# A decoder kernel of four gated layers: the setup's loads in eight transfers, the sums a block ahead, and normalised rows made by ScalarE in two of its stages

## The edit

Four things are changed. `Norm` gets a place (`at`) in wider rooms `stats` and `sm`, so that two blocks' small numbers stand side by side, and a form `on_act`, in which DVE also makes minus the mean (one more small operation), POOL multiplies it by the root, and ACT makes the result as root times row plus that product. The setup loads x and context in eight transfers of 512 KB by turns into rooms of their own, with the constants behind the first two and the weights behind the last; DVE makes the sums of a block before the result of the block before it; PE turns a block's context ahead of its x; `gatew` lies in `kT`. At the end of the second experts four rooms take the four reads, all issued together; DVE only combines and sums, ACT makes the results. In the linear attention `ts4`, `xs4`, `post` and `nrm` have two rooms, `kv` four; ACT makes the results; DVE makes the additions and sums of a block ahead of the residual of the block before; PE turns block b - 2 after the products of block b; the loops over blocks are written out.

```diff
-        stats = sb("stats", [P, 4, 6])
-        sm = sb("sm", [P, 8, 4])
+        stats = sb("stats", [P, 16, 6])
+        sm = sb("sm", [P, 10, 16])
...
+                if self.on_act:
+                    dve.tensor_scalar(sm[:, 8, q], sm[:, 0, q], -0.5, None, ALU.mult)
...
+                pool.tensor_tensor(sm[:, 7, self.q], sm[:, 6, self.q], mhalf[:, 0:self.w], ALU.pow).then_inc(self.rstd, 1)
+                if self.on_act:
+                    pool.wait_ge(self.rstd, 2 * (blk * self.per + j) + 1)
+                    pool.tensor_tensor(sm[:, 9, self.q], sm[:, 8, self.q], sm[:, 7, self.q], ALU.mult).then_inc(self.rstd, 1)
...
+            def result_on_act(self, act, blk, j, outs, tiles):
+
+                act.wait_ge(self.rstd, 2 * (blk * self.per + j) + 2)
+                for t in range(self.w):
+                    ins = act.activation(outs(t), tiles(t), ACT.Identity, bias=self.part(9, t), scale=self.part(7, t))
+                ins.then_inc(self.link, 1)
...
+                    for blk in range(NB):
+                        tiles = slice(blk * 4, blk * 4 + 4)
+                        sp.dma_start(x_tok[:, tiles, :], a["x"].rearrange("(t p) d -> p t d", p=P)[:, tiles, :]).then_inc(x_in[blk], 16)
+                        sp.dma_start(ctx_tok[:, tiles, :], a["ctx"].rearrange("(t p) d -> p t d", p=P)[:, tiles, :]).then_inc(ctx_in[blk], 16)
+                        if blk == 0:
+                            for dst, src in ((cols, "cols"), (gatew, "gatew"), (rep, "rep")):
+                                sp.dma_start(dst[:], a[src]).then_inc(ld_const, 16)
+                            sp.dma_start(bvT[:, :], a["rows"][0:1, :].rearrange("o (k p) -> p (o k)", p=P), allow_slow_non_contiguous=True).then_inc(ld_const, 16)
+                            sp.dma_start(gates[:, :], a["g"].unsqueeze(0).broadcast_to([P, 8])).then_inc(ld_const, 16)
+                            sp.dma_start(small[:, :], a["small"].unsqueeze(0).broadcast_to([P, NSMALL])).then_inc(ld_const, 16)
                     load_att(sp, 0, 0)
...
+                    def statistics(blk):
+                        dve.wait_ge(x_in[blk], 16)
+                        nrm[blk % 2].statistics(dve, blk // 2, 0, lambda t: x_tok[:, blk * 4 + t, :])
+
+                    def result(blk):
+                        if blk >= 2:
+                            dve.wait_ge(turned, turning(blk - 2, "x", 1) + 1)
+                        nrm[blk % 2].result(dve, blk // 2, 0, lambda t: xs4[blk % 2][:, t, :], lambda t: x_tok[:, blk * 4 + t, :])
+
+                    statistics(0)
+                    for blk in range(NB):
+                        if blk + 1 < NB:
+                            statistics(blk + 1)
+                        result(blk)
...
+                    for blk in range(NB):
+                        for u in range(2):
+                            no = turning(blk, "ctx", u)
+                            pe.wait_ge(ctx_in[blk], 16)
+                            wait(pe, kept, no - 7)
+                            transpose_pair(pe, no % 8, ctx_tok[:, blk * 4 + 2 * u:blk * 4 + 2 * u + 2, :]).then_inc(turned, 1)
+                        pe.wait_ge(nrm[blk % 2].link, nrm[blk % 2].done(blk // 2, 0))
+                        for u in range(2):
+                            no = turning(blk, "x", u)
+                            wait(pe, kept, no - 7)
+                            transpose_pair(pe, no % 8, xs4[blk % 2][:, 2 * u:2 * u + 2, :]).then_inc(turned, 1)
...
+            gat = [x[:, i * 4:i * 4 + 4, :] for x in values for i in range(2)]
...
+                        dve.wait_ge(got[blk], 16)
+                        for t in range(4):
+                            i = blk * 4 + t
+                            ins = dve.scalar_tensor_tensor(x_tok[:, i, :], gat[blk][:, t, :], gate(gi), x_tok[:, i, :], ALU.mult, ALU.add)
+                        ins.then_inc(added, 1)
+                        dve.wait_ge(added, blk + 1)
+                        if blk >= 2:
+                            dve.wait_ge(nrm[blk % 2].link, nrm[blk % 2].done(blk // 2 - 1, 0))
+                        nrm[blk % 2].statistics(dve, blk // 2, 0, lambda t: x_tok[:, blk * 4 + t, :])
...
+                        rows = a["yg"][blk * BLK:(blk + 1) * BLK]
+                        sp.dma_start(gat[blk], rows.rearrange("(t p) d -> p t d", p=P)).then_inc(got[blk], 16)
...
+                    def result(blk):
+                        nrm[blk % 2].result_on_act(act, blk // 2, 0, lambda t: normalised(blk, t), lambda t: x_tok[:, blk * 4 + t, :])
+
+                    result(0)
                     for blk in range(NB):
+                        if blk + 1 < NB:
+                            result(blk + 1)
                         norm_T(blk)
...
+            kv = [probT[:, blk] for blk in range(NB)]
...
+            post = [Norm(n + f"post{i}", 1, 4, 4 * i) for i in range(2)]
+            nrm = [Norm(n + f"norm{i}", 1, 4, 8 + 4 * i, on_act=True) for i in range(2)]
+            ts4 = [hbuf[:, i * 1024:(i + 1) * 1024].rearrange("p (t d) -> p t d", t=4) for i in range(2)]
+            xs4 = [hbuf[:, (2 + i) * 1024:(3 + i) * 1024].rearrange("p (t d) -> p t d", t=4) for i in range(2)]
...
+                    own_heads(1)
+                    add_rows(1)
+                    for blk in range(NB):
+                        post[blk % 2].power(pool, blk // 2, 0)
+                        if blk:
+                            nrm[(blk - 1) % 2].power(pool, (blk - 1) // 2, 0)
+                        if blk + 2 < NB:
+                            own_heads(blk + 2)
+                            add_rows(blk + 2)
+                    nrm[(NB - 1) % 2].power(pool, (NB - 1) // 2, 0)
...
+                    def turned(blk):
+                        nrm[blk % 2].result_on_act(act, blk // 2, 0, lambda t: xs4[blk % 2][:, t, :], x_of(blk))
                         for u in range(2):
                             act.wait_ge(n_full, blk * 2 + (u + 1))
                             store_T(act, xnT, 7 - u, blk, u).then_inc(xT_in, 1)
...
+                        if blk >= 2:
+                            turned(blk - 2)
+                    turned(NB - 2)
+                    turned(NB - 1)
...
+                    def outputs(blk):
+                        ts = ts4[blk % 2]
+                        dve.wait_ge(pre, blk * 2 + 1)
                         for u in range(2):
                             dve.wait_ge(o_full, blk * 2 + (u + 1))
                             for t in range(2):
                                 i = 2 * u + t
-                                ins = dve.scalar_tensor_tensor(ts4[:, i, :], ps[:, 2 + u, t * D:(t + 1) * D], anym[:, 1, ds(blk * 4 + i, 1)],
-                                                               xb[:, ds(blk * 4 + i, 1), :][:, 0, :], ALU.add, ALU.add)
+                                ins = dve.scalar_tensor_tensor(ts[:, i, :], ps[:, 2 + u, t * D:(t + 1) * D], anym[:, 1, blk * 4 + i:blk * 4 + i + 1],
+                                                               xb[:, blk * 4 + i, :], ALU.add, ALU.add)
                             ins.then_inc(o_in, 1)
                         dve.wait_ge(o_in, blk * 2 + 2)
...
+                        post[blk % 2].statistics(dve, blk // 2, 0, lambda t: ts[:, t, :])
+
+                    def residual(blk):
+                        own, nxt = post[blk % 2], nrm[blk % 2]
+                        dve.wait_ge(pre, blk * 2 + 2)
+                        own.add_scaled(dve, blk // 2, 0, lambda t: ts4[blk % 2][:, t, :], rowsA[:, 3, :], x_of(blk))
+                        dve.wait_ge(own.link, own.done(blk // 2, 0))
+                        if blk >= 2:
+                            dve.wait_ge(nxt.link, nxt.done(blk // 2 - 1, 0))
+                        nxt.statistics(dve, blk // 2, 0, x_of(blk))
+
+                    outputs(0)
+                    for blk in range(NB):
+                        if blk + 1 < NB:
+                            outputs(blk + 1)
+                        residual(blk)
...
+                    def turn(blk):
+                        pe.wait_ge(nrm[blk % 2].link, nrm[blk % 2].done(blk // 2, 0))
+                        for u in range(2):
+                            wait(pe, xT_in, (blk - 1) * 2 + u + 1)
+                            transpose_pair(pe, 7 - u, xs4[blk % 2][:, 2 * u:2 * u + 2, :]).then_inc(n_full, 1)
...
+                        if blk >= 2:
+                            turn(blk - 2)
+                    turn(NB - 2)
+                    turn(NB - 1)
```

## The computation

```python
def _layernorm(x, eps=1e-05):
    return (x - mean(x)) / sqrt(var(x) + eps)

# the attention of layer 2: no softmax, scores times values, then a norm of its own
def _L2_xattn_ref(q, k, v, ...):
    score = einsum('bhqd,bhkd->bhqk', Q, K) / dk
    ctx = einsum('bhqk,bhkd->bhqd', where(mask, -inf, score), V)
    x = q + ctx @ wo.T + bo
    return ln_g * (x - mu) * rsqrt(var + 1e-5) + ln_b

x = x + tanh(g_xattn[0]) * _L0_xattn_ref(_layernorm(x), ctx, ctx, ...)   # softmax attention
x = x + tanh(g_ffn[0])   * _L0_ffn_ref(_layernorm(x), ...)               # 8 experts, 2 a row, and a shared one
x = x + tanh(g_xattn[1]) * _L1_xattn_ref(ctx, ctx, _layernorm(x), ...)   # softmax attention
x = x + tanh(g_ffn[1])   * _L1_ffn_ref(_layernorm(x), ...)               # 4 experts, 1 a row
x = x + tanh(g_xattn[2]) * _L2_xattn_ref(_layernorm(x), ctx, ctx, mask, ...)
x = x + tanh(g_ffn[2])   * _L2_ffn_ref(_layernorm(x), ...)               # three trees of experts, attention
x = x + tanh(g_xattn[3]) * _L3_xattn_ref(_layernorm(x), ctx, ctx, ...)
x = x + tanh(g_ffn[3])   * _L3_ffn_ref(_layernorm(x), ...)
```

## The kernel as it stood

| what | before |
|---|---|
| median of three runs | 1634.62 us (1631.44 to 1638.3) |
| the profiled execution, its own time | 1636.16 us |
| its span, first to last instruction | 1634.4 us |
| mean granted TensorE clock | 0.924 |
| busy in the span: PE, DVE, ACT, POOL | 1416.4, 717.8, 640.4, 487.6 us |
| setup | 0 to 36.34 us |
| end of the second experts, last product to next stage | 1079.29 to 1116.24 us |
| linear attention | 1116.24 to 1191.43 us |

### Profiler output for the unedited kernel

The page is one execution under the profiler, slowest core; times in us unless marked ns, Lnnn a source line. Parts: engine busy times, 40 slices in busy tenths (PEclk is TensorE's granted clock), DMA queues, the critical chain, the costliest instruction groups (busy, mean ns, idle before and its releaser), DMA issues. The chain is left out here.

```text
span 1634.4 us, 29506 instructions
## 1 busy us (share of the span) xinstructions
PE 1416.4 (87%) x9657; PEld 1140.0 (70%) x9658; DVE 717.8 (44%) x2268; ACT 640.4 (39%) x1437; POOL 487.6 (30%) x548
## 2 busy tenths in 40 slices
PE   3999987999999999699997999955678898777598
PEld 3567765699999986467775899943455777645487
DVE  3467734300000006267752400037853563659585
ACT  2255542144444442146653244421234444323352
POOL 2455541022222210223322022215227534021330
PEclk8799998999999999779998999977789999988799
DMA  5800005456656633000002655520035875010000
GB/s 175 255 2 2 2 2 187 139 183 206 203 190 206 200 127 113 0 1 2 1 2 79 221 175 201 195 90 1 0 136 182 284 219 163 4 52 1 1 26 26
DMA packets 111838, 173.73 MB, mean 106 GB/s; under 512 B 20316, under 2 KB 88558, under 8 KB 111226
## 3 DMA queue, kind: packets, MB, share of 16 engines
q1 hardware_dynamic: 101567, 144.26, 27.6%
q0 software_dynamic: 10176, 28.24, 4.9%
HBM read 133.06 MB, written 39.35 MB: 105 GB/s over the span
## 5 line engine op out<-in xcount | busy, mean ns | idle before, releaser
L1384 ACT ACTIVATE kT<-ps,b_sb 128x128 f32<-128x128 f32 x312 | 114.7, 368 | 155.7 <-PE ps L1493 134.7
L672 ACT ACTIVATE wbuf<-ps 128x512 f32<-128x512 f32 (+1 forms) x256 | 123.4, 542 | 87.6 <-PE ps L910 87.2
L1493 PEld LDWEIGHTS ps<-qT,wbuf 128*128 128x128 f32 x1248 | 145.4, 192 | 3.9 <-issue 1.9
L1493 PE MATMUL ps<-qT,wbuf 128*128 128x128 f32 x1248 | 145.7, 275 | 1.7 <-issue 1.7
L1503 PE MATMUL ps<-L0f_second,kT 128*128 x624 | 141.1, 379 | 0.0
L270 POOL TENSOR_TENSOR sm<-sm,mhalf 128x4 f32<-128x4 f32 (+1 forms) x40 | 43.8, 1094 | 315.8 <-DVE sm L265 315.8
L1503 PEld LDWEIGHTS ps<-L0f_second,kT 128*128 128x128 f32 x624 | 115.5, 190 | 14.1
L334 ACT ACTIVATE xnT<-ps 128x512 f32<-128x512 f32 (+1 forms) x64 | 37.1, 596 | 199.8 <-PE ps L311 97.7
L910 PE MATMUL ps<-nmT_r,sel_r 32*128 32x256 f32 (+1 forms) x512 | 109.7, 428 | 0.0
L715 DVE CUSTOM_DVE_ANT_0 ps<-ps,ts 128x128 f32<-128x128 f32 (+1 forms) x256 | 83.2, 391 | 45.7 <-PE ps L886 45.7
L718 DVE TENSOR_REDUCE nmax<-ps 128x2 f32<-128x512 f32 x128 | 80.4, 684 | 49.2 <-PE ps L886 49.1
(11 more groups left out here) (442 smaller groups left out, 3191.4 us busy)
## 6 DMA issues: line engine op xcount, KB each, us to landing
wbuf<-in_L_w SPq DMA_DIRECT2D x66, 1024.0 KB, 5.5
tree_rows<-rt SPq DMA_DIRECT2D x3, 3151.0 KB, 26.1
prob<-tree_rows SPq DMA_DIRECT2D x69, 137.0 KB, 3.8
tree_outputs<-probT SPq DMA_DIRECT2D x69, 128.0 KB, 3.1
L0f_second<-in_L_w SPq DMA_DIRECT2D x8, 1024.0 KB, 11.9
ts<-in_L_b SPq DMA_DIRECT2D x58, 128.0 KB, 2.9
wbuf<-in_L_rec SPq DMA_DIRECT2D x3, 2048.0 KB, 8.5
expert_rows<-vbuf SPq DMA_DIRECT2D x2, 2048.0 KB, 10.5
```

Source lines behind the costliest of these rows:

```text
L672: act.activation(PT[:, k, :, q0:], ps[:, a_bank("ST", b, k), :].rearrange("p (h s) -> p h s", h=2)[:, :, q0:], ACT.Exp, scale=scale).then_ ...
L1384: act.activation(hs[:, f, :], hidden(f), func, bias=b1_sb[:, v, f:f + 1]).then_inc(h_in, 1)
L1493: ins = pe.matmul(hidden(f), first[v][:, kk, f * P:(f + 1) * P], xgT[:, kk, :], start=(kk == 0), stop=(kk == KD - 1))
```

## On the chip

Change in run time: -1.2%.

The changed kernel takes 1614.57 us, the median of four runs (1610.79 to 1617.18), against 1633.61 for the kernel before in the same job: a ratio of 0.9876 (95% interval 0.9854 to 0.9899), or 19.0 us. The forecast was 1613.8. Its profiled execution took 1616.99 us, with a span of 1615.0.

A forecast was written before the change was run, and what follows sets the result against it. Outside the PE-bound attention stretch, 148.5 us of setup, experts' end and linear attention were taken as chains of waits. Gains 10.5 + 5.5 + 4.8 = 20.8 us from the median 1634.62 gave 1613.8 us, range 1607 to 1622.

The forecast's parts named there:

- 10.5: Setup: gain in us from split transfers and earlier weights, 9.8 plus 0.7 at PE's start (8 to 12).
- 5.5: End of second experts: gain in us from power and result leaving DVE's chain (4 to 6).
- 4.8: Linear attention: gain in us, stage's last store at 1185.9 against 1190.64 (0 to 8).
- six constants for which I allow 1 us (bounds 0 and 2): Setup: delay allowed for the constants ahead of the second x block, putting its landing at 8.9 us.
- near 27: Setup, a sign to look for: PE's first product of the next stage near 27 us, against 37.56 before.
- Rival (b): Setup: 512 KB transfers run in series, 3.9 us each, so setup saves nothing; 1624.3 us, chance 0.08.
- a hold: Linear attention: block 2's small DVE operations wait for two POOL operations, up to 4.7 us, costed at nothing.
- the long results: Linear attention: four DVE results took 6.28 us, each waiting for a POOL operation; moving to ACT worth 4.9.
- (a): Linear attention keeps its length, since waits and POOL's lock give the 4.8 us back; 1618.6 us, chance 0.16.
- (c): Both (a) and Rival (b) together, in linear stage and setup; 1629 us, chance 0.05.
- (d): All three stages reach their good ends, 12 + 6 + 8 us; 1608.6 us, chance 0.08.
- (e): Attention stretch: granted clock falls to half for part, 21 us of loss undo the gain; slower, chance 0.03.

The follow-up runs named there:

- only_setup: The kernel before with only the setup of the changed kernel; 1621.46 us, ratio 0.9921 to the kernel before.
- all_free: Changed kernel with constants behind the fourth context block, GpSimd's rows for blocks 0 to 2 before the first power, all turns last; 1603.02 us, ratio 0.9821 to the kernel before.
- rows_two: Changed kernel, linear attention: GpSimd makes rows of blocks 0 to 2 before the first power, block 3's behind it; linear stage 71.42 us against 69.99, time 1615.88 us.
- turn_last: Changed kernel, linear attention: PE and ACT turn all four blocks behind block 3's products; linear stage 68.18 us against 69.99, time 1612.47 us.
- linear_free: Changed kernel with GpSimd's rows of blocks 0 to 2 before the first power and all four turns last; linear stage 64.62 us against 69.99, time 1606.75 us.
- linear_dve: Changed kernel, linear attention: VectorE makes the scaled results instead of ScalarE, rooms and order kept; linear stage 75.99 us against 69.99, time 1621.64 us.
- rows_ahead: Changed kernel, linear attention: GpSimd makes rows and own heads of all four blocks before the first power; linear stage 72.26 us against 69.99, time 1615.08 us.
- only_linear: The kernel before with only the linear attention of the changed kernel; linear stage 68.70 us, time 1628.89 us, ratio 0.9957 to the kernel before.

## Looking back

### Why the prediction was right

**The sum.** Predicted 10.5 + 5.5 + 4.8 = 20.8; the stages give 10.3 (PE's start, 37.6 to a median of 27.3), 6.0 and 5.3 (medians of the linear stage, 75.22 to 69.93), together 21.6. The time fell by 19.0, with an interval of 16.5 to 23.9.

**Setup.** The size held by luck: two terms were wrong and cancelled. The step that failed is "six constants for which I allow 1 us (bounds 0 and 2)": they cost 2.6. Each held SP for 0.4 to 0.7 us, so the transfer behind them was issued 3.4 us later, and the rate fell to 118 and 143 GB/s for 2 us (only_setup). The first landing came at 5.0 to 5.6 and not at 4.7. Two 512 KB transfers more cost 3.0 (5.42 to 8.44 in all_free), against 2 x 1.6. So the second landing was at 11.1 and not at 8.9 (7.9 to 9.9). On the other side, from that landing to the last store's end it took 14.8 us (12.90 to 27.69) and not 16.9: 3.64 a block, not 3.85, and 2.0 behind the last result, not 2.9. PE's start "near 27" came at 26.8 to 27.8 in seven profiles. No run takes the setup's changes singly (transfers, rooms, order of the sums, weights), so how they share the 10.1 us is read from traces alone. In the kernel before the sums of the second and the third block stood here:

```profile
14.55 0.42 DVE L247 BATCH_NORM_STATS2 stats<-x_tok 128x6 f32 x1
...
19.43 0.42 DVE L247 BATCH_NORM_STATS2 stats<-x_tok 128x6 f32 x1
```

So the second sums come 3.4 us earlier, a block costs 3.64 and not 4.9, and from the second sums to the setup's end it takes 15.6 us and not 21.8. Rival (b) is out: all_free moved 346 to 387 GB/s with several 512 KB transfers in flight, and its second x block, third in line, was there at 8.44, where series gives 12.5 (0.79 + 3 x 3.9). The Trainium skill ("DMA: Bandwidth & Descriptors", Bandwidth), whose 1 MiB a transfer spoke for it, is not borne out for transfers that are in flight together.

**Experts' end.** Mechanism right, 0.5 too small: 4.05 a block, not 4.2; the product 0.20 to 0.30, as taken; four ACT results 2.07, not 1.9.

**Linear attention.** Each wait came where it was put and at about its size: 4.81 (some 4), 2.85 (2.7), products of 5.29 (5.53), a hold of 4.2 (up to 4.7), covered by PE. The 4.8 was sized with the old stage's start; from like starts the stage gave 6.5. rows_two shows the cover, turn_last and linear_free that the hold is worth 3.6 us once the cover is gone (68.18 to 64.62). That the move to ACT saves the long results is shown by linear_dve; there four results took 6.36 beside three operations of POOL's (1.26, 2.38 and 2.38), so not each waited for one of its own, as the prediction had it. The Trainium skill ("SBUF — State Buffer", Who interferes with whom) is borne out: ACT's results took 2.08 beside a POOL that was adding and 2.07 at the experts' end, and DVE's two-input operations were held (1.84 and 2.31 us instead of 0.16). DVE's results, with one input of rows and two numbers a row, were held as well (6.36).

**Rivals.** (a) needs a linear stage near 75; it took 68.7 to 70.0. (c) falls with (a) and (b). (d) asks for 26 us in all; the stages gave 21.6. (e): the attention stretch has a granted clock of 0.98 against 1.00, and the loss of 21 us and more that it asks for is nowhere.

### What to carry to other kernels

In a line of transfers the first block that the work can't start without goes ahead of all small constants: each costs its issue (0.4 to 0.7 us here), and the queue can run low behind them. Where two engines wait for each other in a ring, taking one wait away can make the stage longer; look for what else becomes late, and take both. What a move off VectorE brings depends on what the work waited for there: 6.0 us in the linear stage, where GpSimd held it, and 1.7 at the experts' end, where its results took their usual 1.38. So move first what GpSimd holds. Set stages against each other from like starts: here the granted clock of the first products alone moved one by 1 us.

### What was not expected of the hardware

- One profile is not enough for a transfer: the same setup landed its second block between 10.6 and 11.6 us in seven profiles and at 12.9 in one, and that one gave the first reading of the result.
- A row of short operations is held more than once: five of 0.16 us waited for operations of POOL, one after another, 9.5 us in all (rows_ahead).
- The same wait can leave TensorE at either level. The eight turning products of block 0 took 1.10 us behind a wait of 2.85 in the changed kernel (granted clock 1.00, the 2.4 GHz level) and 1.96 behind one of 2.86 in only_linear (0.52, for the most part 1.2 GHz). Up to the products behind q it came to the same, 7.00 and 6.99.
